# Four folded picks a chunk in layers three and four, with half-width relation products

**Trace summary.** The page is one execution under the profiler, slowest core; times in us unless marked ns, Lnnn a source line. Parts: engine busy times, 40 slices in busy tenths (PEclk is TensorE's granted clock), DMA queues, the critical chain, the costliest instruction groups (busy, mean ns, idle before and its releaser), DMA issues. The chain is left out here.

```text
span 3591.5 us, 60830 instructions
## 1 busy us (share of the span) xinstructions
PE 2471.6 (69%) x23363; PEld 1982.4 (55%) x23363; DVE 2449.5 (68%) x2908; ACT 633.4 (18%) x1078; POOL 2464.4 (69%) x2567
## 2 busy tenths in 40 slices
PE   7689999995788888878445545454465556565562
PEld 6478888885677777764333334343333444444442
DVE  7776776764565656643577777777656878788784
ACT  0011111111222222216111111111140111111110
POOL 3577777775776676641777777777637777777775
PEclk9999999996899999979777777777777888888885
DMA  2122222222333343327222222222242222222221
GB/s 51 36 61 66 67 59 67 67 58 52 94 103 97 91 108 92 98 60 297 52 52 52 59 51 60 51 60 52 57 160 52 58 53 60 52 60 54 58 60 44
DMA packets 130506, 258.79 MB, mean 72 GB/s; under 512 B 60869, under 2 KB 60869, under 8 KB 127157
## 3 DMA queue, kind: packets, MB, share of 16 engines
q1 hardware_dynamic: 46182, 173.10, 13.5%
q0 software_dynamic: 81120, 83.23, 12.9%
q10 hardware_dynamic: 3149, 1.71, 0.3%
HBM read 113.08 MB, written 144.26 MB: 72 GB/s over the span
## 5 line engine op out<-in xcount | busy, mean ns | idle before, releaser
L539 POOL DMA_INDIRECT got<-table,idx x2435 | 2327.3, 956 | 945.3 <-issue 732.0
L801 PE MATMUL psB<-hist_mem,ytiles 128*128 128x256 bf16 (+1 forms) x5544 | 591.2, 271 | 102.5 <-ACT got L640 102.1
L801 PEld LDWEIGHTS psB<-hist_mem,ytiles 128*128 128x128 bf16 x5544 | 504.2, 102 | 182.6 <-issue 83.2
L801 PE MATMUL psB<-parts,ytiles 128*128 128x256 bf16 (+1 forms) x5544 | 557.2, 262 | 26.5 <-ACT got L640 13.6
L801 PEld LDWEIGHTS psB<-parts,ytiles 128*128 128x128 bf16 x5544 | 486.3, 98 | 90.3 <-issue 14.1
L909 PE MATMUL psA<-ytiles,hist_mem 128*128 128x128 bf16 x6600 | 448.0, 237 | 28.3 <-DVE ytiles L1254 28.3
L909 PEld LDWEIGHTS psA<-ytiles,hist_mem 128*128 128x128 bf16 x6600 | 437.3, 108 | 44.1 <-DVE ytiles L1254 28.8
L1207 DVE TENSOR_TENSOR_SCAN msgT<-psB,msgT 128x368 f32<-128x368 f32 x544 | 457.9, 905 | 4.7
L881 PE MATMUL psB<-ident_h,src_c 128*128 128x128 f16 x165 | 30.7, 282 | 610.6 <-DVE ytiles L1254 402.7
L1286 DVE TENSOR_REDUCE got<-attr_mem 128x64 f32<-128x1024 f32 (+1 forms) x165 | 428.6, 2598 | 5.7
L1167 DVE COPY_PREDICATED psB<-pick_bits,psB 128x256 f32<-128x256 int32 x264 | 112.1, 424 | 398.7 <-PE psB L801 398.7
(11 more groups left out here) (209 smaller groups left out, 2855.3 us busy)
## 6 DMA issues: line engine op xcount, KB each, us to landing
running_sums<-run SPq DMA_DIRECT2D x136, 736.0 KB, 3.3
got<-table,idx POOLq DMA_INDIRECT x2435
table<-ytiles SPq DMA_DIRECT2D x25, 1024.0 KB, 4.0
attr_mem<-in_edge_attr_dram SPq DMA_DIRECT2D x68, 368.0 KB
table<-ytiles SPq DMA_DIRECT2D x25, 512.0 KB, 2.7
ends_sum<-running_sums,end_i POOLq DMA_INDIRECT x100, 2.5
table<-side SPq DMA_DIRECT2D x5, 160.0 KB, 3.0
table<-feats SPq DMA_DIRECT2D x5, 160.0 KB, 2.1
```

Of the source, the lines that this page charges most:

```text
L539: nc.gpsimd.indirect_dma_start(out=got[b][:, s * D:(s + 1) * D], out_offset=None, in_=tables[layer], in_offset=bass.IndirectOffsetOnAxis(a ...
L801: last = nc.tensor.matmul(folded(j)[:, i, 0:w, :], hot_pair(j)[:, i, c, :], table_parts[layer][:, FOLD * c:FOLD * c + w, k * D:(k + 1) * D ...
```

**Starting point.**

| what | before |
|---|---|
| time, median of 3 | 3589.72 us |
| profiled execution, its span | 3593.34 us, 3591.5 us |
| busy: TensorE, its weight loads | 2471.6 us (69%), 1982.4 us (55%) |
| busy: VectorE, ScalarE, GpSimd | 2449.5 us (68%), 633.4 us (18%), 2464.4 us (69%) |
| gathers of rows on GpSimd (L539) | 2435, 956 ns each |
| 300 to 400 us (layer one): TensorE busy (matmuls), VectorE busy, granted clock | 98.97 us (972), 71.88 us, 1.00 |
| 1200 to 1300 us (layer two) | 87.73 us (859), 59.98 us, 0.95 |
| 2000 to 2100 us (layer three) | 49.55 us (466), 75.14 us, 0.74 |
| 2900 to 3000 us (layer four) | 61.42 us (686), 81.51 us, 0.85 |

**Computes.**

```python
x = _layernorm(x + L0(x, src, dst, ...))                    # layer one: segment sums of x[src]/sqrt(deg), then @ W.T + b
x = _layernorm(x + L1(x, edge_index, edge_attr, ...))       # layer two: relu(x[src] + edge_attr), summed, then @ W.T
# layer three
rel_weight = einsum('rb,bio->rio', coeff, basis)            # 32 x 64 x 64
msg = x[src] @ rel_weight[edge_type_32]; out = segment_sum(msg, dst) / max(in_degree, 1) + x @ self_weight + bias
x = _layernorm(x + out)
# layer four
transformed = einsum('nd,rdo->nro', h, weight)              # 16 relations
msg = transformed[src, edge_type_16] * norm; out = relu(segment_sum(msg, dst))
x = _layernorm(x + out)
```

**Change tried.**

- Layers three and four pick 4 slots a chunk in place of 2 and 3, so that GpSimd gathers 19 rows a chunk in place of 21 and 20.
- The row is picked folded, as in layers one and two: two predicated copies choose one node of four.
- The picked row is written into the lower or the upper 64 rows, the other half being zero, by the lowest bit of its relation. It is split in three bf16 parts (VectorE and ScalarE in turn) and transposed on TensorE, and one product of 128 rows with a weight matrix of half the columns (`rel_w`: even relations in the lower 64 rows, odd ones in the upper) gives half the relations. Six terms of parts replace three.
- The relation's other bits choose the wanted 64 columns by predicated copies (4 levels in layer three, 3 in layer four) in place of mask and reduce; ScalarE places the result.
- Twelve DMAs load `rel_w` from SBUF to SBUF, issued between layer two's stores of sums and the stores of layer three's table.
- In layers one and two the first two unfoldings of a chunk move ahead of the scan (the second ahead of its last lane), and ScalarE's placing of them ahead of its copy of the sums.
- The one-hots for the degree counts are laid out with two slots side by side.

```diff
-    ALL_PICKS = [8, 8, 2, 3]
+    ALL_PICKS = [8, 8, 4, 4]
...
+            def load_sides():
+                sp.wait_ge(s_aps, 2 * PAIRS)
+                for n, (w, R) in ((2, (rel2, R2)), (3, (rel3, R3))):
+                    for k in range(3):
+                        for side in range(2):
+                            sp.dma_start(rel_w[n][side * HALF:(side + 1) * HALF, k, :].rearrange("i (r o) -> i r o", o=D),
+                                         w[k][0:HALF, :].rearrange("i (r s o) -> i r s o", s=2, o=D)[:, :, side, :])\
+                                .then_inc(s_relw, 16)
...
+                def split_rows(trip, b, q):                                    # ScalarE
+                    pair = rel_pairs(layer, trip, b) + q + 1
+                    act.wait_ge(s_sided, pair)
+                    nc.scalar.copy(side_parts[0], sided).then_inc(s_high, 1)
+                    act.wait_ge(s_rrest, pair)
+                    nc.scalar.copy(side_parts[1], sided_rest).then_inc(s_mid, 1)
+                    act.wait_ge(s_rturn, pair)
+                    nc.scalar.copy(picked_T[:, :, :, :], rel_turned).then_inc(s_rcop, 1)
...
-                for s in range(CH):
-                    last = nc.tensor.matmul(hist, hot_lo[b][:, :, :, s].rearrange("p h w -> p (h w)"),
-                                            hot_hi[b][:, :, s:CP:CH],
+                for k in range(CP // 2):
+                    last = nc.tensor.matmul(hist, hot_lo[b][:, k, :, :].rearrange("p w s -> p (w s)"),
+                                            hot_hi[b][:, :, 2 * k:2 * k + 2],
...
+            def multiply_rel(layer, trip, b, q, s):                            # TensorE
+                slot = rel_slots(layer, trip, b) + 2 * q + s
+                if s == 0:
+                    pe.wait_ge(s_rcop, rel_pairs(layer, trip, b) + q + 1)
+                if some(slot - 1):
+                    pe.wait_ge(s_put, slot - 1)
+                terms = ((0, 0), (0, 1), (0, 2), (1, 0), (1, 1), (2, 0))
+                for n, (part, w) in enumerate(terms):
+                    for col in range(0, WIDE_W[layer], BANK):
+                        last = nc.tensor.matmul(rel_out(layer, s)[:, col:col + BANK], picked_T[:, s, part, :],
+                                                rel_w[layer][:, w, col:col + BANK],
+                                                start=(n == 0), stop=(n == len(terms) - 1), skip_group_check=True)
+                last.then_inc(s_prod, 1)
+
+            def beside_rel(layer, trip, b):
...
+                for q in range(PLACES[layer]):
+                    turn_rel(layer, *nxt, q)
+                    ahead = (*nxt, q + 1) if q + 1 < PLACES[layer] else (*after, 0) if after else None
+                    for s in range(2):
+                        if ahead:
+                            pick_rel(layer, *ahead, s)
+                        multiply_rel(layer, *nxt, q, s)
...
                 if nxt:
                     select(layer, *nxt, 3)
+                    unfold(layer, *nxt, 0)
                 carry_in(layer, trip, b)
-                for q in range(Q):
+                for q in range(Q - 1):
                     scan_lane(b, q)
+                if nxt:
+                    unfold(layer, *nxt, 1)
+                scan_lane(b, Q - 1)
                 if layer == 0:
                     hot(PAIRS, trip, b, dst_lo, dst_hi)
-                if nxt:
-                    unfold(layer, *nxt, 0)
-                    unfold(layer, *nxt, 1)
...
+            def split_rel(layer, trip, b, q, meanwhile):                       # VectorE
...
+                nc.vector.copy_predicated(
+                    rel_fold[:, :, 0:2, :].rearrange("p s h f -> p s (h f)"),
+                    odd[:, :, w - 2].unsqueeze(2).broadcast_to([P, 2, 2 * D]),
+                    rel_fold[:, :, 2:4, :].rearrange("p s h f -> p s (h f)")).then_inc(s_rhalf, 1)
...
+                nc.vector.copy_predicated(rel_fold[:, :, 0, :], odd[:, :, w - 1].unsqueeze(2).broadcast_to([P, 2, D]),
+                                          rel_fold[:, :, 1, :]).then_inc(s_rfold, 1)
...
+                    ALU.mult).then_inc(s_sided, 1)
+                v.wait_ge(s_high, done)
+                nc.vector.tensor_tensor(sided_rest, sided, side_parts[0], ALU.subtract).then_inc(s_rrest, 1)
+                meanwhile()
+                v.wait_ge(s_mid, done)
+                nc.vector.tensor_tensor(side_parts[2], sided_rest, side_parts[1], ALU.subtract).then_inc(s_low, 1)
...
+            def rel_chunk(layer, trip, b):
+                nxt = following(trip, b)
+                after = following(*nxt) if nxt else None
                 if nxt:
...
+                    bits_rel(layer, *nxt)
...
+                for q in range(PLACES[layer]):
+                    if nxt:
+                        split_rel(layer, *nxt, q, lambda: ahead(q))
+                    if q == 1 and not whole(trip, b):
+                        carry_in(layer, trip, b)
+                        scan_lane(b, 0)
+                    if q:
+                        if nxt:
+                            choose_rel(layer, *nxt, q - 1)
+                    elif not whole(trip, b):
+                        choose_rel(layer, trip, b, PLACES[layer] - 1)
+                        if layer == 3:
+                            rel_message(layer, trip, b)
...
+                for lane in range(1, Q):
+                    scan_lane(b, lane)
```

More of the change, by code:

```diff
@@ L60, in gnn_stack @@
     HOT_PAIRS = 4
[L61 to L64, removed]
+    PLACES = [-(-k // 2) for k in ALL_PICKS]
     PICKED_CHUNKS = 2 * PAIRS - 1
@@ L138, in hist_low @@
         def hist_low(n):
-            return hist_mem[:, n * HIST:n * HIST + HALF * CP].rearrange("p (h w t) -> p h w t", h=2, t=CH)
+            return hist_mem[:, n * HIST:n * HIST + HALF * CP].rearrange("p (k w s) -> p k w s", w=HALF, s=2)
         def hist_high(n):
@@ L243, in folded, with rel_out @@
             return psB[:, (2 + j % 2) * BANK:(3 + j % 2) * BANK].rearrange("p (s h f) -> p s h f", s=2, f=D)
[L245 to L249, removed]
+        rel_fold = psA[:, 2 * BANK:3 * BANK].rearrange("p (s h f) -> p s h f", s=2, f=D)
+        rel_turned = psA[:, 3 * BANK:3 * BANK + 3 * P].bitcast(bf16).rearrange("p (s k e) -> p s k e", s=2, k=3)
+        def rel_out(layer, s):
+            if layer == 2:
+                return psA[:, 0:2 * BANK] if s else psB[:, 2 * BANK:4 * BANK]
+            return psB[:, (2 + s) * BANK:(3 + s) * BANK]
         hist = psA[:, 3 * BANK:3 * BANK + 2 * HC]
@@ L613, in chunks, with place_rel @@
                             act.wait_ge(s_yst[y], 16 * stored(WIDE[layer][1] + COLS, y))
[L614 to L629, removed]
+                    nc.scalar.copy(fold_ramp, fold_base[:, :].unsqueeze(2).broadcast_to([P, ROWS_OF_COLS, P]))\
+                        .then_inc(s_ramp, 1)
+                def split_rows(trip, b, q):
[6 more added lines that the diff above has]
+                    nc.scalar.copy(picked_T[:, :, :, :], rel_turned).then_inc(s_rcop, 1)
+                def place_rel(trip, b, q):
+                    for s in range(2):
+                        i = 2 * q + s
+                        act.wait_ge(s_level, levels_before(layer, trip, b) + LEVELS[layer] * (i + 1))
+                        at = (C - ALL_PICKS[layer] + i) * D
+                        nc.scalar.copy(got[b][:, at:at + D], rel_out(layer, s)[:, 0:D]).then_inc(s_put, 1)
                 def stage_attr(trip, b):
@@ L664, in body @@
                                 stage_attr(*next_chunk)
[L665 to L671, removed]
                         else:
                             spread(layer, trip, b)
+                        if layer == 0:
                             act.wait_ge(s_used[b], n + 1)
                             stage_rows(layer, trip, b)
-                        if layer > 1 and following(trip, b):
-                            copy_picked(*following(trip, b))
+                        if layer > 1:
+                            rel_chunk(trip, b)
+                        if layer < 2 and following(trip, b) and not whole(trip, b):
+                            place(*following(trip, b), 0)
+                            place(*following(trip, b), 1)
                         act.wait_ge(s_scan[b], n + 1)
@@ L871, in by_parts @@
                 return last
[L873 to L900, removed]
-                for i in range(K):
-                    at = (K * (b + 1) + i) % 2
-                    pe.wait_ge(s_rsel, slots + i + 1)
-                    if some(slots + i - 1):
-                        pe.wait_ge(s_rcop, slots + i - 1)
-                    for k in range(2):
-                        for c in range(COLS):
-                            last = nc.tensor.matmul(picked_ps(at)[:, k, :],
-                                                    table_parts[layer][:, c, k * D:(k + 2) * D],
-                                                    hot_src[i % REL_HOTS[layer]][:, c, :],
```

(147 more changed lines are left out.)

170 lines of the change are left out of this document (87 added, 83 removed).

**After the run.** Faster: a run takes 5.1% less time than it did.

The changed kernel takes 3407.0 us (median of 4 runs, 3404.3 to 3407.4) against 3589.96 us: a ratio of 0.9488, 95% interval 0.9472 to 0.9505, 183 us less. The profiled execution spans 3402.5 us.

What follows compares the result with a forecast made beforehand. GpSimd's gathers were taken to bound layers three and four, picks layer two, and TensorE to be 99% busy in layer one. Sum: 3590 - 60 - 38 - 30 + 5 = 3467 us, say 3465 us; range 3400 to 3550 us.

Steps and rivals of the forecast that it cites:

- layer two's term: Layer two, held by its picks: earlier unfolding returns up to 1.5 us a chunk, 50 us; 30 us booked.
- Gathers in layers three and four: Layers three and four: GpSimd's gathers set the pace; 66 and 33 fewer give 82 and 41 us, booked 60 and 38.
- What must fit under 23.7 us in layer three: Layer three, per chunk: TensorE some 20 us plus two split waits of about 1.5 us; VectorE an estimated 17 us.
- Gives little: Layer one, with TensorE 99% busy: little gain, no term in the sum.
- The load of half weights: Loading half weights in 128-byte pieces before the table stores: costs perhaps 5 us.
- The way to slower: Layer three: split waits keep TensorE's clock at 0.74, 27 us a chunk; time about 3615 us; slower given 0.11.

**Why the prediction was right, and where it was not.**

The kernel got faster by 183 us (3590 to 3407 us) for two reasons that stand apart. In layers three and four GpSimd's gathers set the pace, and the change takes 99 of them away: 114 us. In layers one and two a pick is finished in two steps: VectorE unfolds it (it chooses one node of four by two predicated copies), and ScalarE places the result in the chunk's buffer. The change does this for the first picks of a chunk before the scan into running sums is done instead of after it: 72 us, of which 61.5 us are layer two's. With the old order of layers one and two put back in the changed kernel, layers three and four kept their times (827.5 and 827.9 us), and the kernel took 3504 us, 97 us more, since the old order then also meets the new layout of the degree counts (told under layer one below).

The forecast was 3465 us, with a range of 3400 to 3550 us, so the 3407 us lie near its fast end. The gain was booked at 123 us and came to 183 us: the bottlenecks were named rightly, but layer two's term was mis-sized by half, and in part for a reason that the sum did not hold.

- **Gathers in layers three and four.** The prediction said that 66 and 33 gathers fewer, at 1.25 us each, are worth at most 82 and 41 us. The layers lost 77.6 and 36.7 us, and GpSimd still waits for nothing but issue there (24.4 and 24.7 us in 100, the gap between gathers). That step held. With four picks a chunk made the old way (a select over all nodes, then mask and reduce over all relations), at the same number of gathers, the kernel took 4274 us: the gathers are only worth something because the new pick is short.
- **What must fit under 23.7 us in layer three.** The prediction put TensorE at 20 us a chunk and two waits of about 1.5 us for the split of the picked rows into bf16 parts, 23 us, and VectorE at 17 us. The waits were 1.52 and 1.43 us in one chunk; TensorE is busy 82.04 us in 100, 19.4 us a chunk, and VectorE 67.84 us, 16 us a chunk. The mechanism held, and the booking of 60 of the 82 us was too timid, as work that ends below the pace of the gathers costs nothing. But it fits by less than was thought: with two more gathers a chunk left out, layer three's chunks came every 23.6 us, only 0.2 us under the 23.8 us of the changed kernel's gathers, and the layer gained 17 us where 82 us of gathers were taken off it.
- **Layer two, the term that was mis-sized.** The prediction saw that TensorE idles for ScalarE's placing (9.9 us in 100) and GpSimd for the row numbers (10.2 us), allowed up to 1.5 us a chunk, 50 us, and booked 30 us; 61.5 us came. VectorE's messages (its sums of a chunk's rows with their edge features, one operation a chunk) come every 18.72 us in place of 20.56, 1.84 us less. 18.7 us is the floor that 15 gathers at 1.25 us set, and GpSimd now waits for row numbers only 0.6 us in 100. The wait for the placing did not go: it fell from 2.5 us to between 1.5 and 2.0 us in most chunks, a smaller fall than the 1.5 us a chunk that the prediction hoped to get back. The rest came by the clock, which the sum left out.
- **The clock in layer two.** Of 30 waits of 2.46 to 2.49 us in layer two of the kernel before, 19 were followed by 84 matmuls in about 10 us and 11 by the same matmuls in 8.38 us. So its chunks came in two lengths: one of 19.51 us, with a granted clock of 1.00 (all at the upper level, 2.4 GHz), was followed by one of 21.17 us at 0.92. In the changed kernel, from the third chunk on, the matmuls behind this wait take 8.38 us each time, and the granted clock of the stretch rose from 0.95 to 1.00. As an estimate from these lengths, the shorter wait is worth 0.8 us a chunk (19.5 to 18.7 us), about 26 us over the layer, and the clock the other 1.0 us, about 35 us; no run separates the two.
- **Layer one.** "Gives little", with TensorE 99% busy, was near (10 us). The early unfolding and placing carry these: with them, and with the one-hots of the degree counts laid out as before, layer one took 679.8 us against 692.2 us before, and the kernel 3406 us. The new layout of the counts adds nothing to that, and alone in the old kernel it made the kernel slower: 3621 us, with layer one at 722.2 us. It takes 1.1 us a chunk off TensorE (12 matmuls in 1.24 us in place of 2.37), VectorE's compare ahead of the unfolding got longer (1.4 us in place of 1.0 us), and TensorE, which had been kept busy by the counts, now stood up to 2.07 us for the placing. The matmuls behind such a wait took 10.04 us in place of 8.38, and the granted clock of the stretch fell from 1.00 to 0.95.
- **The load of half weights.** Booked at 5 us, for which no row stood, it shows no cost: from layer two's first gather of sums to layer three's first gather it is 106.6 us with it and 107.7 us without.
- **The way to slower.** The prediction's rival had TensorE stay at a clock of 0.74 in layer three through the split's waits. It is granted 1.00 there, at 82 us busy in 100 where it had been 50. The Trainium skill, TensorE: Matmul & The Clock Gate, section What's actually happening, says that the throttled state is the default and activity releases it; the trace agrees, with these two numbers.

**What to carry to other kernels.**

When an engine that issues work without a break sets a layer's pace, count what it issues, and ask of the replacement only whether it fits below that pace; what lies just below costs nothing, even 0.2 us below. Where two engines hand a result on, a wait belongs to the last of them: here unfolding early on VectorE with the placing left late on ScalarE took 3691 us, where the same kernel with both late took 3504 us. A layer that a late chain holds shows only part of the lateness in the engine that feeds it, as this runs ahead until it is held up; the rest comes due at the layer's end (44 and 18 us in layer two). So take the pace of a stage from the work that comes last in it, and count the end as well. And shortening work that fills a wait can cost time: the shorter counts did, until the unfolding and placing were moved ahead.

**What the runs showed of the hardware.**

A gather on GpSimd takes 0.94 us, but in layer one, where one of them meets VectorE's compares of bf16 one-hots, that one is longer, in the timeline of the changed kernel:

```profile
321.45 0.93 DVE L1123 TENSOR_TENSOR hist_mem<-hist_mem,dst_lo 128x1536 bf16<-128x1536 bf16 x1
322.30 0.78 DVE L1125 TENSOR_TENSOR hist_mem<-hist_mem,dst_hi 128x1150 bf16<-128x1150 bf16 x1
322.36 1.54 POOL L560 DMA_INDIRECT got<-table,idx  x1 [0.30 <-issue]
```

That is 0.6 us a chunk, and layer one's gathers average 984 ns. The Trainium skill, SBUF — State Buffer, section Who interferes with whom, says that a two-input VectorE operation with both inputs in SBUF contends with GpSimd's reads; the trace agrees with it here. It also shows how unequal the price is: in layer three (1700 to 2400 us) the 142 gathers that meet one of the split's subtractions, which also have both inputs in SBUF and last 0.42 us, average 0.97 us, and the 417 others 0.94 us.

The layout of the degree counts' one-hots in SBUF has a price on TensorE: 12 matmuls of 100 columns took 2.37 us with the weight columns 12 elements apart (a load of 146 ns) and 1.24 us with them side by side (112 ns). The stride of the other operand changed with it, so how much of the 1.1 us is the weights' is not shown. A predicated copy from PSUM to PSUM in layer three of the changed kernel took 0.23, 0.30, 0.43 and 0.69 us for 64, 128, 256 and 512 elements a partition.
